# Cross-attention and experts: down projections on two row halves, dispatch inside block 7, a semaphore for the gate bias, gathers ahead of the last store

## What was changed

The second chunk (64 rows) of `H` is laid out on both halves of the partitions, 256 columns each, and `WS2`'s second chunk is loaded twice. The down projection does the first chunk for all four token groups and then the second chunk in alternating row halves and PSUM banks. Block 7's gate and up products alternate with the first three dispatch groups; the fourth comes after the down projection of block 6, and `places` after `block_gu(5)`. The products of a block wait for single steps of the previous silu. The gate bias has its own semaphore, waited for where it is added. All eight gathers are issued before the wait for the stores. Positions of `T2` and `GB` in memory are exchanged.

```diff
+        NT = TILES * E
+        T2 = keep(ff, "T2", [P, 2, NT], f32)
         GB = keep(ff, "GB", [P, E], f32)
...
-                sp.dma_start(WS2[0:IB, 1, :], ws2[IA:I, :]).then_inc(ws_in, 16)
+                for h in range(2):
+                    sp.dma_start(WS2[h * IB:(h + 1) * IB, 1, :], ws2[IA:I, :]).then_inc(ws_in, 16)
...
-            sp.dma_start(GB[:, :], gate_b.to_broadcast([P, E])).then_inc(rc_in, 16)
+            sp.dma_start(GB[:, :], gate_b.to_broadcast([P, E])).then_inc(gb_in, 16)
...
-                pool.wait_ge(silu_done, m * 4 + 4)
+                pool.wait_ge(silu_done, m * 6 + 6)
...
-                pool.tensor_tensor(H[0:IB, q, 1, :], GA[0:IB, q, 1, :], UA[0:IB, q, 1, :], ALU.mult).then_inc(h_done, 1)
+                pool.tensor_tensor(H[:, q, 1, 0:256], GA[:, q, 1, 0:256], UA[:, q, 1, 0:256], ALU.mult).then_inc(h_done, 1)
...
-            for e in range(WRING):
+            for e in range(XRING):
                 gather(e)
             pool.wait_ge(res_stored, 32 * BLOCKS)
             for e in range(E):
-                if e == 0:
-                    for n in range(WRING, XRING):
-                        gather(n)
-                elif XRING + e - 1 < E:
+                if e and XRING + e - 1 < E:
                     gather(XRING + e - 1)
...
-                act.activation(GA[0:IB, q, 1, :], B[bank + 2][0:IB, :], ACT.Silu).then_inc(silu_done, 1)
-                act.activation(UA[0:IB, q, 1, :], B[bank + 2][IB:2 * IB, :], ACT.Copy).then_inc(silu_done, 1)
+                for h in range(2):
+                    act.activation(GA[h * IB:(h + 1) * IB, q, 1, 0:256], B[bank + 2][0:IB, h * 256:(h + 1) * 256], ACT.Silu).then_inc(silu_done, 1)
+                    act.activation(UA[h * IB:(h + 1) * IB, q, 1, 0:256], B[bank + 2][IB:2 * IB, h * 256:(h + 1) * 256], ACT.Copy).then_inc(silu_done, 1)
...
+            def block_part(m, k):
+
+                pe.wait_ge(silu_done, 6 if m == 2 else m * 6 - 5 + (k if k < 2 else 5))
+                gu_part(m, k, k)
...
                 for j in range(4):
-                    o = B[3 + j // 2][:, (j % 2) * D:(j % 2 + 1) * D]
-                    pe.matmul(o, H[0:IA, q, 0, j * P:(j + 1) * P], WS2[0:IA, 0, :], start=True, stop=False)
-                    last = pe.matmul(o, H[0:IB, q, 1, j * P:(j + 1) * P], WS2[0:IB, 1, :], start=False, stop=True)
+                    pe.matmul(B[3 + j // 2][:, (j % 2) * D:(j % 2 + 1) * D], H[0:IA, q, 0, j * P:(j + 1) * P], WS2[0:IA, 0, :],
+                              start=(j % 2 == 0), stop=False, skip_group_check=True)
+                for j in range(2):
+                    for h in range(2):
+                        rows = slice(h * IB, (h + 1) * IB)
+                        last = pe.matmul(B[3 + h][:, j * D:(j + 1) * D], H[rows, q, 1, j * P:(j + 1) * P], WS2[rows, 1, :],
+                                         start=False, stop=True, skip_group_check=True)
                 last.then_inc(dn_done, 1)
...
+            block_gu(5)
             places()
-            block_gu(5)
             block_down(4)
             block_gu(6)
+            block_down(5)
             fills()
-            for c in range(4):
+            for c in range(3):
+                block_part(7, c)
                 dispatch(c)
-            block_down(5)
-            block_gu(7)
...
             block_down(BLOCKS - 2)
+            dispatch(3)
+            block_down(BLOCKS - 1)
             expert_t(0)
             expert_t(1)
             expert_gu(0)
-            block_down(BLOCKS - 1)
...
-            dve.wait_ge(rc_in, 32)
+            dve.wait_ge(rc_in, 16)
             logits_in(0)
...
+            dve.wait_ge(gb_in, 16)
             link(dve.tensor_tensor(en(KEY[:, :]), en(SC[:, :]), per_expert(GB[:, :]), ALU.add))
...
-            res(3)
             dve.wait_ge(filled, 1)
             link(dve.tensor_tensor(vacant[:, :], vacant[:, :], B[6][:, E:2 * E], ALU.mult))
+            res(3)
+            late_h(BLOCKS - 1)
...
             res(5)
-            late_h(BLOCKS - 1)
...
+            res(6)
             xe(0)
             xe(1)
-            res(6)
+            res(7)
             he(0)
-            res(7)
```

## The computation

```python
z = _layernorm(x)                                   # 4096 x 256
scores = sqrt(softplus(z @ gate_w.T))               # 16 experts
_, idx = top_k(scores + gate_b, 2)
w = take_along_axis(scores, idx); w = w / w.sum(1)
pos = ...                                           # place of each pair in its expert's list
valid = pos < 128
buf[e, posc] += z                                   # 16 x 128 x 256
out = (silu(buf @ W1[e].T) * (buf @ W3[e].T)) @ W2[e].T      # inner width 176
y = sum over the 2 experts of out[e, posc] * w * valid
shared = (silu(z @ Ws1.T) * (z @ Ws3.T)) @ Ws2.T             # inner width 176
return x + y + shared
```

## Where the time went without the edit

| | us |
|---|---|
| median of three runs | 404.41 |
| profiled execution, its time | 403.64 |
| its span | 401.7 |
| TensorE busy | 339.7 (85%) |
| VectorE busy | 257.3 (64%) |
| ScalarE busy | 197.4 (49%) |
| GpSimd busy | 181.6 (45%) |
| DMA of the scatters, share of the chain from 262 us on | 43.2% |
| granted TensorE clock, 270 to 280 us | 0.96 |
| granted TensorE clock, 280 to 290 us | 0.50 |
| granted TensorE clock, 290 to 300 us | 0.86 |

### One profiled run, no edit

How to read it: one execution, slowest core, us unless ns; L and a number is a source line. 1 busy time by engine, 2 the same in 40 slices (tenths; PEclk the granted TensorE clock), 3 DMA queues, 4 the chain that set the end, 5 groups by cost and what they waited for, 6 DMA issues and landing times.

```text
span 401.7 us, 9695 instructions
## 1 busy us (share of the span) xinstructions
PE 339.7 (85%) x2998; PEld 229.8 (57%) x2999; DVE 257.3 (64%) x817; ACT 197.4 (49%) x416; POOL 181.6 (45%) x262
## 2 busy tenths in 40 slices
PE   7589999999999999999995999999999699669100
PEld 5467777777777777776752344446446577556000
DVE  5889999999999999987331569699224343222100
ACT  2677768778877877787546274333123001001000
POOL 4576655665576556555124022225500543553341
PEclk9899999999999999999998899998599779886655
DMA  7709411111111111111103500420411869762222
GB/s 179 196 4 262 110 22 31 31 20 32 31 32 20 32 31 19 33 32 35 34 26 92 152 0 0 90 95 27 135 52 52 219 161 241 178 160 41 26 26 26
DMA packets 50309, 29.98 MB, mean 75 GB/s; under 512 B 29552, under 2 KB 47264, under 8 KB 50288
## 3 DMA queue, kind: packets, MB, share of 16 engines
q1 hardware_dynamic: 47216, 25.38, 23.4%
q0 software_dynamic: 3072, 4.33, 6.6%
HBM read 18.94 MB, written 10.75 MB: 74 GB/s over the span
## 4 chain that ended last, share of the span: by engine, by line
PE 32%; DMA 19%; issue 18%; POOL 17%; DVE 7%; ACT 3%; POOLq 1%; SPq 1%; DVEq 0%; ACTq 0%
DMA out<-YE,idx 15%; PE PS L684 11%; POOL QKT L376 6%; PE PS L747 6%; PE PS L746 5%; POOL rstd L366 5%; POOL XH L355 3%; PE PS L673 2%; POOL KBD L218 2%; DMA pickf<-const_pick 2%; PE PS L658 2%; PE PS L691 1%; DVE YE L1091 1%; DVE rp L922 1%; PE PS L813 1%
## 5 line engine op out<-in xcount | busy, mean ns | idle before, releaser
L355 POOL TENSOR_TENSOR XH<-XH,zero 128x128 f32<-128x128 f32 x64 | 27.7, 454 | 56.8 <-ACT XH L446 56.8
L684 PE MATMUL PS<-ZT,WS 128*112 128x512 f32 (+1 forms) x96 | 45.5, 617 | 0.0
L416 POOL DMA_INDIRECT out<-YE,idx x16 | 25.2, 1574 | 42.3 <-DVE YE L1091 26.9
L366 POOL TENSOR_TENSOR rstd<-var_in,neghalf 128x3 f32<-128x3 f32 (+2 forms) x40 | 31.0, 774 | 24.1 <-DVE negmean L906 18.9
L941 DVE TENSOR_REDUCE MX<-PS 128x16 bf16<-128x1024 f32 x32 | 38.9, 1217 | 4.3 <-PE PS L640 4.2
L618 PE MATMUL PS<-QKT,KBD 64*128 64x128 f32 x512 | 37.2, 285 | 0.0
L673 PE MATMUL PS<-WO,OT 128*128 128x256 f32 x128 | 36.2, 405 | 0.5 <-issue 0.5
L376 POOL TENSOR_TENSOR QKT<-rp 128x384 f32<-128x384 f32 x32 | 32.8, 1026 | 2.7 <-PE PS L626 0.6
L382 POOL TENSOR_TENSOR H<-GA,UA 112x512 f32<-112x512 f32 x7 | 10.5, 1496 | 50.2 <-ACT UA L512 50.2
L483 ACT ACTIVATE PT<-PS 128x1024 f32<-128x1024 f32 x32 | 32.2, 1006 | 1.5 <-PE PS L626 1.4
L618 PEld LDWEIGHTS PS<-QKT,KBD 64*128 64x128 f32 x512 | 31.1, 187 | 2.2
(11 more groups left out here) (145 smaller groups left out, 761.3 us busy)
## 6 DMA issues: line engine op xcount, KB each, us to landing
W<-w SPq DMA_DIRECT2D x16, 352.0 KB, 3.5
z_rows<-Z SPq DMA_DIRECT2D x32, 128.0 KB, 1.7
out<-ZT SPq DMA_DIRECT2D x16, 256.0 KB, 2.5
VBD<-ctx SPq DMA_DIRECT2D x128, 8.0 KB, 2.0
X<-x SPq DMA_DIRECT2D x1, 2048.0 KB, 11.2
W<-w SPq DMA_DIRECT2D x16, 112.0 KB, 3.5
X<-x SPq DMA_DIRECT2D x1, 1024.0 KB, 5.8
W<-w SPq DMA_DIRECT2D x16, 64.0 KB, 3.9
```

The lines of the kernel that those rows point to most:

```text
L355: pool.tensor_tensor(hs[:, :, 1 - h, :], xs[:, :, h, :], zero[:, :].unsqueeze(1).to_broadcast([P, 16, 8]), ALU.add).then_inc(swap_done, 1)
L366: pool.tensor_tensor(rstd[:, q, lo:hi], var_in[:, q, lo:hi], neghalf[:, lo:hi], ALU.pow).then_inc(rstd_done, 1)
L684: last = pe.matmul(B[bank][0:hi - lo, :], WS13[:, c, lo:hi], ZT[:, c, cols], start=(c == 0), stop=(c == 1))
```

## Measured

New time over old: 0.9355, so faster.

The changed kernel takes 377.71 us (median of four runs, 375.64 to 378.93), against 404.01 us for the kernel before in the same comparison: ratio 0.9355, 95% interval 0.9279 to 0.9431. The kernel before spreads more than the changed one (in the comparisons of the experiments from 394.83 to 404.99 us, the short ones at the higher mean granted clock, and against those the gain would be 17 to 27 us), and the comparisons leave disturbed runs out, so a ratio can differ from the quotient of two medians.

What follows compares the result with a forecast made beforehand. TensorE's work from 215 to 309 us, then sixteen serial scatters, were taken to bound the kernel. Terms of 6.5, 10, 4 and 0 us, put down as 20, gave 404.4 - 20 = 384.4; predicted 385 us, range 378 to 395.

Steps and rivals of the forecast that it cites:

- the overlap: Down projection: two row halves overlap, as seen in the attention (68 ns a half-row pass, 129 ns a full-row one).
- gate bias apart: Gate logits on TensorE: own semaphore for the bias removes the 4.4 us wait and slow stretch behind it, 6.5 us.
- eight down projections, at full clock: 64-row products of each block's down projection: 2.5 us become about 1.25 us by overlapping halves; eight blocks, 10 us.
- low clock behind dispatch: TensorE, 280 to 290 us at clock 0.50: dispatch between block 7's parts avoids most of it, 4 us of 5.8.
- The late lists and early gathers: Before the first scatter: four gathers (5 us) move ahead, but late lists make TensorE wait some 4 us; gain 0.
- The end as a shift of the first scatter: End of kernel: sixteen serial scatters, first at 318.87 us; bringing the first forward brings the end forward by as much.

## Looking back

### Why the prediction was wrong: the overlap right, the order of the products not seen

The main cause: a down projection fell from 4.83 to 2.79 us, and eight of them stood on TensorE's chain to the first scatter (GpSimd's first write of an expert's result onto the output), 8 x 2.04 = 16.3 us of the 26 us measured. In the changed kernel seven still stand ahead of the lists, 14.3 us; the eighth runs beside the first gathers. Of the 2.04 us, 1.18 us come from the order of the products and 0.86 us from the two row halves. With the 112-row and 64-row products taking turns again, and all else of the change kept, a down projection took 4.83 us and the kernel 392.12 us, 14.4 us more, ratio 0.9752 instead of 0.9355. The finer waits on the silu and the exchanged positions in memory had no run of their own; the terms below leave almost nothing for them.

The shift of the first scatter between the two profiled executions, 318.87 - 292.63 = 26.2 us, term by term (dispatch is the 64 short products that turn masks into lists of tokens; the gathers fetch the tokens' rows by those lists):

| term | forecast | measured |
|---|---|---|
| gate bias apart | 6.5 | 5.9 |
| eight down projections, at full clock | 10 | 16.3 |
| low clock behind dispatch | 4 | 5.8 |
| first expert's transposes and products no longer ahead of the last down projection | not named | 2.5 |
| last down projection to first scatter, 10.1 us before, 14.0 us after | 0 | -4.0 |
| small rest (start of the stretch, new short waits) | - | -0.3 |
| sum (the forecast's terms give 20.5, put down as 20) | 20 | 26.2 |

- **The step that failed** is the price of a down projection. The forecast took its eight 64-row passes as 2.5 us (0.63 us a pair), halved that for the overlap of two row halves, and left the 112-row products as they were: 1.25 us a block, 10 us in all. It did not see that the 0.63 us for a pair was 2 x 0.216 us of work and 0.2 us for the change between 112 and 64 rows, in both kinds of product. Putting the products in order by chunk takes six of the seven changes away. With that order alone in the old kernel a down projection took 3.65 us: 1.18 us from the order, which the forecast had at nothing, and the remaining 0.86 us from the halves. The halving itself held: eight passes of 0.216 us, 1.73 us, became 0.86 us. The forecast's 1.25 us was too much only because the changes were in the 2.5 us that it halved.
- On changing rows, the Trainium skill, "TensorEngine Tiling (Array Packing)", Key Properties, says that changing the tiling mode, and not only the tile, drains TensorE. The traces agree as far as they go: the weight loads stand idle for 0.33 us at each change between 112 and 64 rows, about 0.2 us of it is lost, and within a run of equal products of a down projection they do not stand idle. A drain is not seen in them, nor that 112 and 64 rows are two such modes.
- **The gate bias** was sized well: 6.5 us (its parts as given, 4.4 + 1.7 + 0.6, make 6.7), and 5.9 us measured. With its wait put back the kernel took 382.56 us, the wait of 3.04 us for the load stood in the chain, and the first scatter came 5.5 us later.
- **The low clock**, of which the forecast expected to save 4 us by doing dispatch between the parts of block 7, was right as a row and not shown as a cause. In the profiled execution before, a granted clock of 0.50 made a down projection 9.06 us instead of 4.83 us and block 7 6.91 us instead of 5.33 us, 5.8 us together; after, the granted clock is 1.00 up to 282 us. But with dispatch in one piece, ahead of the last two down projections, the kernel took 374.41 us, ratio 0.9326 against 0.9355: the clock fell there too, and was back within 4 us. And with the 112-row and 64-row products mixed again, dispatch still taking turns, the clock was 0.50 from 292 to 304 us and the last down projection took 8.90 us. So the 5.8 us are the difference of two profiled executions, and no run shows that taking turns gained them; the kernel before took as little as 394.83 us in an execution with a mean granted clock of 0.936, against 0.907 in the profiled one. Why the low stretch was over 11 us long in some kernels and 4 us at most in others was not settled. With the order of the products alone changed in the old kernel it was long again, but there TensorE had also stood waiting ahead of it.
- **The late lists and early gathers**, a gain and a wait that the forecast set against each other, were to come to nothing; with the first expert's products moved behind the last down projection they come to 2.5 - 4.0 = -1.5 us. The lists are ready at 276 us, right behind TensorE's own work, but the first two experts' rows land only by 283.4 us, the first expert's products run at a lowered clock (2.44 us against 1.32 us for one 7 us later), and ScalarE, in program order, does the first expert's silu ahead of block 7's copy, which waits from about 278.6 to 287.07 us. The early gathers do earn their place: with four of them behind the stores again the first scatter came at 296.63 us and the kernel took 381.68 us.
- **The end as a shift of the first scatter** held: 26.2 us there, 27.8 us in the span. The scatters went about 1.5 us faster, 81.3 us against 82.8 us, with no cause looked for.
- **The order by itself brought less.** In the old kernel it moved the first scatter only 6.1 us forward (395.1 us, ratio 0.9936, interval 0.9856 to 1.0015, at a lower mean granted clock than the executions it is compared with), of 8 x 1.18 = 9.4 us: TensorE came to dispatch, all four groups in one piece there, sooner than before and waited 2.8 us for VectorE's masks. In the changed kernel with the wait for the gate bias put back, the masks were begun at nearly the same time (264.38 us against 264.58 us) and TensorE came to dispatch at nearly the same time (270.5 us against 270.9 us), and it did not wait: block 7's products stand between the dispatch groups there, while the next mask is built. So earlier routing is not the only way out of this wait.

### What to carry to other kernels

Where matmuls of different row counts take turns, look at the idle time of the weight loads at each change, and price the change apart from the work: grouping equal shapes cost nothing here and gave more than the overlap of two row halves. Where equal work takes different times in one trace (0.43 and 0.63 us a pair), read the longer one as two terms before halving it. And when an engine is sped up, follow what it will wait for next: here the masks of VectorE when the order alone was changed, and in the whole change the lists, the gathers and one copy behind another on ScalarE.

### What the runs showed of the hardware

- A pair of passes of 256 columns in f32 took 0.63 us when 112-row and 64-row products took turns, and 0.43 us in a run of equal ones (1.73 us for eight 112-row passes).
- A 64-row pass in one half was as long as a 112-row pass (sixteen passes and one change, 3.65 us); spread over both halves, eight 64-row passes and the change took 1.06 us.
- The halves ran side by side even when the program gave four passes to the lower half and then four to the upper: 1.07 us, and 378.13 us for the kernel. They need not take turns in the program. The Trainium skill, "TensorE: Matmul & The Clock Gate", Part 3, has matmuls strictly in program order in their starts and ends; four passes of 0.216 us in a row ahead of the upper half would not leave 1.07 us, so here the measurement decides. The trace does not name the half of a pass; the overlap is read from the total.
- Behind 64 short products in a row (3.6 us) the granted clock fell from 1.00 to 0.50, which is 1.2 GHz, in both kernels that did them in one go. Where they were done sixteen at a time between products of 512 columns it did not fall; behind the fourth sixteen, between products of 256 columns, it stayed at 1.00 in the changed kernel and fell to 0.50 in the one with the products of a down projection mixed. With TensorE busy, the low level lasted 4 us at most behind the one piece in the changed kernel, over 11 us in the kernel before, and about as long, 291 to 305 us, in the mixed one.
